# Four heads' convolution kernels interleaved in DRAM, read back as Toeplitz rows of all heads

## What was changed

The four heads' values of one lag now lie side by side, in `k_f`, in DRAM and in `t_raw`, `t_hi` and `t_lo`. A row of two halves replaces the rows by head: two reads of 512 KB (256 lags of four heads, 4 KB for each partition) instead of four of 256 KB. ScalarE and VectorE split a half in two pieces of two heads each. TensorE loads the blocks of one head with every fourth element; its 48 matmuls run in another order, all heads' first half ahead of their second. The filler while the rows are read goes from 22 to 20 matmuls. `t_raw` gets a place of its own.

```diff
-TOEPLITZ = [(h, slice(0, L)) for h in range(HPC)]
+PIECES = [slice(0, L // 2), slice(L // 2, L)]
+PAIRS = [slice(0, HPC // 2), slice(HPC // 2, HPC)]
+TOEPLITZ = [(at, pair) for at in PIECES for pair in PAIRS]
...
-BUSY_WRITE, BUSY_READ, BUSY_MASK = 11, 22, 8
+BUSY_WRITE, BUSY_READ, BUSY_MASK = 11, 20, 8
...
-    kern = nc.dram_tensor("kern", [COPIES * HPC, KROW], F32, kind="Internal").ap()
+    kern = nc.dram_tensor("kern", [COPIES, KROW * HPC], F32, kind="Internal").ap()
...
-        t_raw = early.enter_context(nc.sbuf_tensor("t_raw", [P, HPC, L], F32))
-    with ExitStack() as early:
-        t_lo = early.enter_context(nc.sbuf_tensor("t_lo", [P, HPC, L], F32R))
-        t_hi = early.enter_context(nc.sbuf_tensor("t_hi", [P, HPC, L], F32R))
+        t_lo = early.enter_context(nc.sbuf_tensor("t_lo", [P, L, HPC], F32R))
+        t_hi = early.enter_context(nc.sbuf_tensor("t_hi", [P, L, HPC], F32R))
...
+    with ExitStack() as shifted:
+        t_raw = shifted.enter_context(nc.sbuf_tensor("t_raw", [P, L, HPC], F32))
...
-            sp.dma_start(kern[:, P - 1:KROW].rearrange("h (a b) -> a h b", b=NB),
-                         k_f[:].rearrange("a r (h b) -> a (r h) b", b=NB)).then_inc(kern_in, 16)
+            sp.dma_start(kern[:, (P - 1) * HPC:].rearrange("r (a x) -> a r x", x=NB * HPC), k_f[:]).then_inc(kern_in, 16)
...
-            for i, (h, at) in enumerate(TOEPLITZ):
-                sp.dma_start(t_raw[:, h, at], bass.AP(tensor=kern.tensor, offset=h * KROW + at.start,
-                                                      ap=[[COPIES, P // COPIES], [HPC * KROW + 1, COPIES], [1, at.stop - at.start]])).then_inc(in_t[i], 16)
-            for i in range(len(TOEPLITZ)):
+            for i, at in enumerate(PIECES):
+                shifted_rows = bass.AP(tensor=kern.tensor, offset=at.start * HPC,
+                                       ap=[[COPIES * HPC, P // COPIES], [(KROW + 1) * HPC, COPIES], [1, (at.stop - at.start) * HPC]])
+                sp.dma_start(t_raw[:, at].rearrange("p q h -> p (q h)"), shifted_rows).then_inc(in_t[i], 16)
+            for i in range(len(PIECES)):
                 sp.wait_ge(in_t[i], 16)
...
-            pk = PK[0:NA, 0:HPC * NB].rearrange("a (h b) -> a h b", b=NB)
+            pk = PK[0:NA, 0:HPC * NB].rearrange("a (b h) -> a h b", h=HPC)
...
+            def lag_blocks(h, i, blocks_of_t, inputs):
+                sums = CONV[h][:, 0:KB * BATCH].rearrange("p (k b) -> p k b", b=BATCH)
+                for d in range(i * KB // 2, (i + 1) * KB // 2):
+                    for x in inputs:
+                        last = pe.matmul(sums[:, d:KB], blocks_of_t[:, block(d), h], x[:, 0:KB - d, h],
+                                         start=(d == 0 and x is a_hi4 and blocks_of_t is t_hi),
+                                         stop=(d == KB - 1 and blocks_of_t is t_lo), skip_group_check=True)
+                return last
+
+            for g in range(len(PAIRS)):
+                heads = range(HPC)[PAIRS[g]]
+                pe.wait_ge(t_high, g + 1)
+                for h in heads:
+                    lag_blocks(h, 0, t_hi, (a_hi4, a_lo4))
+                pe.wait_ge(t_low, g + 1)
+                for h in heads:
+                    lag_blocks(h, 0, t_lo, (a_hi4,))
             for h in range(HPC):
-                sums = CONV[h][:, 0:KB * BATCH].rearrange("p (k b) -> p k b", b=BATCH)
-                ...
-                for d in range(KB):
-                    lag_block(d, t_hi, a_hi4, t_high)
-                    lag_block(d, t_hi, a_lo4, t_high)
-                for d in range(KB):
-                    last = lag_block(d, t_lo, a_hi4, t_low, d == KB - 1)
-                last.then_inc(conv_done, 1)
+                if h % (HPC // 2) == 0:
+                    pe.wait_ge(t_low, len(PAIRS) + h // (HPC // 2) + 1)
+                lag_blocks(h, 1, t_hi, (a_hi4, a_lo4))
+                lag_blocks(h, 1, t_lo, (a_hi4,)).then_inc(conv_done, 1)
...
-                h, at = TOEPLITZ[i]
-                act.wait_ge(in_t[i], 16)
-                act.activation(t_hi[:, h, at], t_raw[:, h, at], ACT.Copy).then_inc(t_high, 1)
+                at, pair = TOEPLITZ[i]
+                act.wait_ge(in_t[i // len(PAIRS)], 16)
+                act.activation(t_hi[:, at, pair], t_raw[:, at, pair], ACT.Copy).then_inc(t_high, 1)
...
-            toeplitz_low(0)
-            toeplitz_low(1)
+            for i in range(len(TOEPLITZ)):
+                toeplitz_low(i)
             after(n_mask)
             mask(0)
-            toeplitz_low(2)
             mask(1)
-            toeplitz_low(3)
```

More of the change, by code:

```diff
@@ L150, in build @@
         marg = tables.enter_context(nc.sbuf_tensor("marg", [P, HPC * NG + HPC], F32))
-        k_f = tables.enter_context(nc.sbuf_tensor("k_f", [NA, COPIES, HPC * NB], F32))
+        k_f = tables.enter_context(nc.sbuf_tensor("k_f", [NA, COPIES, NB * HPC], F32))
+        zeros = tables.enter_context(nc.sbuf_tensor("zeros", [COPIES, (P - 1) * HPC], F32))
     w_t = sb("w_t", [P, KB, L])
@@ L180, in build @@
     drow, dm, onehot = sb("drow", [1, HPC]), sb("dm", [1, HPC, NB]), sb("onehot", [1, NA])
-    zeros = sb("zeros", [COPIES * HPC, P - 1])
     len_i, len_f, cmask = sb("len_i", [P, BATCH], I32), sb("len_f", [P, BATCH]), sb("cmask", [P, KB, BATCH])
     with ExitStack() as early:
-        t_raw = early.enter_context(nc.sbuf_tensor("t_raw", [P, HPC, L], F32))
-    with ExitStack() as early:
-        t_lo = early.enter_context(nc.sbuf_tensor("t_lo", [P, HPC, L], F32R))
-        t_hi = early.enter_context(nc.sbuf_tensor("t_hi", [P, HPC, L], F32R))
+        t_lo = early.enter_context(nc.sbuf_tensor("t_lo", [P, L, HPC], F32R))
+        t_hi = early.enter_context(nc.sbuf_tensor("t_hi", [P, L, HPC], F32R))
     v_f = sb("v_f", [P, TB, L])
@@ L220, in build @@
     in_w = [sem(f"in_w{i}") for i in range(RING)]
-    in_t = [sem(f"in_t{i}") for i in range(len(TOEPLITZ))]
+    in_t = [sem(f"in_t{i}") for i in range(len(PIECES))]
     kern_zero, kern_in, out_done = sem("kern_zero"), sem("kern_in"), sem("out_done")
@@ L303, in _ @@
             sp.wait_ge(consts_set, 1)
-            sp.dma_start(kern[:, 0:P - 1], zeros[:]).then_inc(kern_zero, 16)
+            sp.dma_start(kern[:, 0:(P - 1) * HPC], zeros[:]).then_inc(kern_zero, 16)
             sp.dma_start(len_i[:], bass.AP(tensor=length.tensor, offset=0, ap=[[0, P], [1, BATCH]])).then_inc(in_len, 16)
             sp.wait_ge(kf_ready, 1)
-            sp.dma_start(kern[:, P - 1:KROW].rearrange("h (a b) -> a h b", b=NB),
-                         k_f[:].rearrange("a r (h b) -> a (r h) b", b=NB)).then_inc(kern_in, 16)
+            sp.dma_start(kern[:, (P - 1) * HPC:].rearrange("r (a x) -> a r x", x=NB * HPC), k_f[:]).then_inc(kern_in, 16)
             sp.wait_ge(kern_zero, 16)
             sp.wait_ge(kern_in, 16)
-            for i, (h, at) in enumerate(TOEPLITZ):
-                sp.dma_start(t_raw[:, h, at], bass.AP(tensor=kern.tensor, offset=h * KROW + at.start,
-                                                      ap=[[COPIES, P // COPIES], [HPC * KROW + 1, COPIES], [1, at.stop - at.start]])).then_inc(in_t[i], 16)
-            for i in range(len(TOEPLITZ)):
+            for i, at in enumerate(PIECES):
[3 more added lines that the diff above has]
+            for i in range(len(PIECES)):
                 sp.wait_ge(in_t[i], 16)
@@ L431, in _ @@
             pe.wait_ge(xr_lo, 1)
-            arrivals = {(h, at.start): i + 1 for i, (h, at) in enumerate(TOEPLITZ)}
-            for h in range(HPC):
-                sums = CONV[h][:, 0:KB * BATCH].rearrange("p (k b) -> p k b", b=BATCH)
[L436 to L440, removed]
-                for d in range(KB):
-                    lag_block(d, t_hi, a_hi4, t_high)
-                    lag_block(d, t_hi, a_lo4, t_high)
-                for d in range(KB):
-                    last = lag_block(d, t_lo, a_hi4, t_low, d == KB - 1)
-                last.then_inc(conv_done, 1)
+            def lag_blocks(h, i, blocks_of_t, inputs):
[14 more added lines that the diff above has]
+                    lag_blocks(h, 0, t_lo, (a_hi4,))
+            for h in range(HPC):
+                if h % (HPC // 2) == 0:
+                    pe.wait_ge(t_low, len(PAIRS) + h // (HPC // 2) + 1)
+                lag_blocks(h, 1, t_hi, (a_hi4, a_lo4))
+                lag_blocks(h, 1, t_lo, (a_hi4,)).then_inc(conv_done, 1)
             def gate_up(n, c, mv_hi, mv_lo, halves=None):
@@ L684, in _ @@
             high_part(BY_ACT, 0)
-            for i in range(HPC):
+            for i in range(len(TOEPLITZ)):
                 toeplitz_high(i)
@@ L997, in toeplitz_low @@
             def toeplitz_low(i):
-                h, at = TOEPLITZ[i]
+                at, pair = TOEPLITZ[i]
                 dve.wait_ge(t_high, i + 1)
-                dve.tensor_tensor(t_lo[:, h, at], t_raw[:, h, at], t_hi[:, h, at].bitcast(F32), ALU.subtract).then_inc(t_low, 1)
```

(1 more changed line is left out.)

## What the kernel has to compute

```python
def _get_kernel(log_dt, C, log_A_real, A_imag, length):
    ...
    P = dtA[:, :, None] * jnp.arange(length, dtype=jnp.float32)
    K = 2.0 * jnp.einsum('hn,hnl->hl', Ct, jnp.exp(P)).real
    return K
...
y = jnp.fft.irfft(uf * kf[None], n=n)[..., :Lq]      # y = K * u, causal, per head
y = y + u * D[:, None]
return y * mask[:, None, :]
...
x = x + _L0_ffn_ref(_L0_cond_ref(x, ...), ...)       # gate/up, silu, down: 512 -> 1792 -> 512
x = x + _L1_ffn_ref(_L1_cond_ref(x, ...), ...)       # a second one, 1376 wide with LoRA, then a 512 x 512 layer
```

## Where the time went without the edit

| | before |
|---|---|
| time, median of 3 runs | 177.93 us (177.71 to 179.31) |
| the profiled execution: its own time / its span | 178.44 us / 176.7 us (slowest core; the cores 173.8 to 176.7) |
| granted TensorE clock, mean of each core | 0.994 to 1.000 |
| TensorE matmuls busy | 166.4 us, 94% of the span |
| VectorE / ScalarE busy | 128.0 us, 72% / 110.4 us, 63% |
| DMA: moved / packets | 30.00 MB / 6372 |
| issue to landing, us: `kern<-k_f` / `t_raw<-kern` (x4, 256 KB each) | 2.0 / 5.5 (median) |

### Profiler output for the unedited kernel

How to read it: one execution, slowest core, us unless ns; L and a number is a source line. 1 busy time by engine, 2 the same in 40 slices (tenths; PEclk the granted TensorE clock), 3 DMA queues, 4 the chain that set the end, 5 groups by cost and what they waited for, 6 DMA issues and landing times.

```text
span 176.7 us, 3755 instructions; the slowest of 8 cores (173.8 to 176.7 us)
## 1 busy us (share of the span) xinstructions
PE 166.4 (94%) x1261; PEld 151.2 (86%) x1262; DVE 128.0 (72%) x256; ACT 110.4 (63%) x228; POOL 5.8 (3%) x30
## 2 busy tenths in 40 slices
PE   6768998999999999999999999999999999999980
PEld 1223498999999999999999999999999999998770
DVE  3789676878999997963699966696666677104584
ACT  3549455688599999977484775516654856315172
POOL 3540000000000000000000000000000000000000
PEclk9999999999999999999999999999999999999999
DMA  2572819999965557787299999635730000000003
GB/s 27 127 301 66 213 22 278 273 314 319 361 208 182 178 184 237 267 267 271 69 313 284 269 336 344 244 98 221 265 127 0 4 0 0 0 0 2 4 0 119
DMA packets 6372, 30.00 MB, mean 170 GB/s; under 512 B 1362, under 2 KB 1618, under 8 KB 4690
## 3 DMA queue, kind: packets, MB, share of 16 engines
q1 hardware_dynamic: 5922, 27.67, 49.4%
q10 hardware_dynamic: 432, 2.10, 3.4%
HBM read 29.22 MB, written 0.54 MB: 169 GB/s over the span
## 4 chain that ended last, share of the span: by engine, by line
PE 68%; DMA 11%; DVE 8%; issue 5%; ACT 4%; SPq 1%; DVEq 0%; ACTq 0%
PE bank L395 23%; PE bank L397 23%; PE bank L396 23%; DMA w_raw<-w 5%; DMA t_raw<-kern 4%; DVE w_raw L862 2%; DVE w_low L871 1%; DMA kern<-k_f 1%; SPq L313 1%; DMA par_sb<-par 1%; ACT w_raw L620 1%; DVE exp_f L821 1%; ACT y_b L799 1%; ACT v_f L793 0%; DVE exp_mag_f L821 0%
## 5 line engine op out<-in xcount | busy, mean ns | idle before, releaser
L871 DVE TENSOR_TENSOR w_low<-w_raw,w_high 128x512 fp32r<-128x512 f32 (+3 forms) x53 | 58.4, 1115 | 12.5 <-ACT w_high L637 12.2
L637 ACT ACTIVATE w_high<-w_raw 128x512 fp32r<-128x512 f32 (+3 forms) x53 | 50.0, 967 | 5.0 <-DVE w_raw L862 3.1
L395 PE MATMUL bank<-y_hi,w_high 128*128 128x256 f32 x112 | 31.7, 283 | 0.6 <-DVE y_lo L1015 0.5
L397 PE MATMUL bank<-y_hi,w_low 128*128 128x256 f32 x112 | 31.5, 281 | 0.0
L396 PE MATMUL bank<-y_lo,w_high 128*128 128x256 f32 x112 | 31.5, 281 | 0.0
L395 PE MATMUL bank<-a_hi,w_high 128*128 128x256 f32 x104 | 29.3, 281 | 0.0
L397 PE MATMUL bank<-a_hi,w_low 128*128 128x256 f32 x104 | 29.2, 281 | 0.0
L396 PE MATMUL bank<-a_lo,w_high 128*128 128x256 f32 x104 | 29.2, 280 | 0.0
L698 ACT ACTIVATE h_hi<-act_f 128x256 fp32r<-128x256 f32 x25 | 10.3, 412 | 21.2 <-DVE act_f L1045 21.2
L395 PEld LDWEIGHTS bank<-y_hi,w_high 128*128 128x128 f32 x112 | 21.1, 189 | 1.0 <-issue 1.0
L397 PE MATMUL bank<-h_hi,w_low 128*128 128x256 f32 x78 | 21.9, 281 | 0.0
(11 more groups left out here) (176 smaller groups left out, 288.3 us busy)
## 6 DMA issues: line engine op xcount, KB each, us to landing
w_raw<-w SPq DMA_DIRECT2D x11, 1152.0 KB, 7.8
w_raw<-w SPq DMA_DIRECT2D x12, 768.0 KB, 8.6
w_raw<-w ACTq DMA_DIRECT2D x2, 768.0 KB, 10.8
t_raw<-kern SPq DMA_DIRECT2D x4, 256.0 KB, 5.5
w_raw<-wa SPq DMA_DIRECT2D x1, 1024.0 KB, 6.2
w_t<-wq SPq DMA_DIRECT2D x1, 1024.0 KB, 14.7
x_r<-x_rev ACTq DMA_DIRECT2D x1, 512.0 KB, 6.3
x_n<-x_nat SPq DMA_DIRECT2D x1, 512.0 KB, 17.0
```

The lines of the kernel that those rows point to most:

```text
L395: pe.matmul(out_ap, st_hi, mv_hi, start=start, stop=False, skip_group_check=True)
L397: return pe.matmul(out_ap, st_lo, mv_hi, start=False, stop=stop, skip_group_check=True)
L637: act.activation(high(n, cols), raw(n, cols), ACT.Copy).then_inc(w_hi_done[part], 1)
L871: dve.tensor_tensor(low(n, cols), raw(n, cols), high(n, cols).bitcast(F32), ALU.subtract).then_inc(w_lo_done[part], 1)
```

## Measured

The edit cost 4.6% of the run time.

The kernel after takes 186.54 us (median of 4 runs, 186.04 to 186.73) against 178.19 us before (median of 4, the profiled execution among them): a ratio of 1.0455, 95% interval 1.0399 to 1.0511. It is 8.4 us slower. The profiled execution took 186.68 us, its span on the slowest core (core 3) is 184.9 us.

A forecast was written before the change was run, and what follows sets the result against it. The prediction took TensorE to bound the kernel, so the start of its first gate/up matmul counts. Gains of 0.3 (store), 0.2 (convolution order) and about 0.1 us sum to 0.6 us, giving 177.3 us, range 175.6 to 180.2.

The forecast's parts named there:

- The time hangs on when the first gate/up matmul can start: TensorE, from its first gate/up matmul at 28.43 us: busy practically without a gap, so that matmul's start is what counts.
- The convolution stays at 0.12 us a matmul and gains 0.2 us from the new order: Convolution on TensorE: 48 matmuls, 0.12 us each with hardly a wait; the new order takes out perhaps 0.2 us.
- its rival: Convolution's weight loads of every fourth element take twice as long: 5.8 us more, about 183 us; chance 0.2.
- The first Toeplitz piece lands where it did, within half a microsecond: First Toeplitz read, now 512 KB instead of 256: expected where it was relative to the store, within half a microsecond.
- The store of the rows lands 0.3 us sooner: Store of the kernel rows, 2.0 us to landing: 32 runs of 512 bytes instead of 128 of 128; 0.3 us off, guessed.
- The reads end 1 to 2 us sooner, and that buys little: Toeplitz reads, 256 packets instead of 512: end 1 to 2 us sooner; earlier weights buy little, as TensorE was already busy.
- The 0.1 us that the prediction's sum adds: Last term of the predicted gain: about 0.1 us, added to 0.3 and 0.2 with no source named.
- The masking behind the convolution stays at its length: Masking between convolution and first gate/up matmul: stays at 1.48 us, as heads still end one by one.

## Review

### Why the prediction was wrong

It said 177.3 us, hardly faster, and the kernel takes 186.54 us, 8.4 us more than before. The main cause is the weight load of every fourth element. A load of 128 x 128 takes 333 ns (median) instead of 192, the 48 matmuls of the convolution start some 0.235 us apart instead of 0.12, and the convolution lasts 11.4 us instead of 5.9 (mean of the cores). The kernel before with the interleaved `t_hi` and `t_lo` alone, its reads and order untouched, took 184.73 us against 178.33, so 6.4 us come from the strided access with what it brings about. From the other side, the change with its reads and order but loads of every second element took 180.33 us, 6.2 us less than with every fourth.

Point by point:

- *The time hangs on when the first gate/up matmul can start.* This held: behind it TensorE is idle for 0.6 to 0.7 us in both kernels in the mean of the cores, and 6.9 of the 7.7 us by which the span grew are its later start.
- *The convolution stays at 0.12 us a matmul and gains 0.2 us from the new order.* This is the step that failed: the convolution grew by 5.6 us. No row that the prediction read had a load with a step, so 0.12 us was carried over to an access that had not been measured. The prediction priced slow loads as its rival ("48 times 0.12 us more is 5.8 us, so about 183 us") with a chance of 0.2. The rival had the mechanism and, for the convolution, nearly the size; its 183 us still fell 3.5 us short, by the late start, the fillers and the matmuls at half clock below. The Trainium skill, "SBUF — State Buffer", on the port swizzle ("Door 1"), says that consecutive accesses need at least two hits in a 16-byte line for full bandwidth. The measurements agree: one element in 16 bytes costs 333 ns a load, two cost 197, four 192. The same note of the Trainium skill gives 4 as the free stride of fp32 elements; here a step of 4 was the slow one. The gain of 0.2 us did not show: in the new order, with loads of every second element, the convolution took 5.85 us at full clock, against 5.87 before in the mean.
- *The first Toeplitz piece lands where it did, within half a microsecond.* From the first read's issue to ScalarE's first split there were 4.0 us before and 4.9 after (mean of the cores). The convolution starts 0.9 us later. The first read is twice as large: its half of the rows had landed at 20.8 us, and half of them had landed at 21.1 us before, with the second of the four reads, but the first quarter alone at 19.7. So the bytes did not come later; the first piece is bigger. Whether packets or the interleaving have a part in it was not tried apart.
- *The store of the rows lands 0.3 us sooner.* It did not: it took 1.9 us instead of 2.0 on the slowest core of each kernel, but 2.1 instead of 2.0 in the mean of the cores, and the first read was issued no earlier (15.9 against 15.8 us).
- *The reads end 1 to 2 us sooner, and that buys little.* This held: the last read landed at 22.2 us instead of 23.4 in the mean (on the slowest cores SyncE went on to the weights at 22.53 instead of 24.34), and TensorE, with those 0.6 to 0.7 us of idle time in both kernels, had no use for it. The 0.1 us that the prediction's sum adds without naming a source did not show.
- *The masking behind the convolution stays at its length.* It grew by 0.4 us. The eight fillers behind the convolution were the cause: at half clock they took 2.06 us instead of 1.19, and on all eight cores the first gate/up matmul started right behind them, with no idle time. With the change's order but loads of every second element the fillers ran at full clock, and the stretch still took 1.8 us: the heads then end 0.7 us apart instead of some 1.4, and the first gate/up matmul waited 0.77 us for the last masked sums.
- *The clock* was not in the sum. It was 1.00 there before and fell to 0.50, 1.2 of 2.4 GHz, on every core. That the strided access is enough for it is shown by the kernel before with `t_hi` and `t_lo` interleaved, reads and order untouched: it fell on all cores, on one behind 6.00 of 6.00 busy us. The first gate/up matmuls then run 0.213 us apart instead of 0.118. In the means, the first gate/up comes 6.9 us later and the span is 7.7 us longer. The clock stays at half for 1.9 us behind that matmul (mean of the cores); at these rates that costs 0.86 us by estimate, about all of the 0.9 between them. The clock was not varied alone, so this share is worked out and not shown.

The sum over the means: 0.9 (late start) + 5.6 (convolution) + 0.4 (up to the first gate/up) + 0.9 (behind it) is, before rounding, 7.7 us of span. The slowest core also lies further above the mean, 1.7 us instead of 1.2, which makes the 8.2 us between the two profiled executions; the medians differ by 8.4.

### What to carry to other kernels

Before a layout is changed to make a transfer's packets longer, price the new access on every engine that reads or writes the tile: here the last rows landed 1.2 us earlier, which nothing waited for, and 48 weight loads on the critical path took 1.7 times as long. If data must be interleaved, keep at least two neighbours of 4 bytes in each 16 for whoever reads: so kept, a load took 197 ns against 192. An engine that is busy for 100% of a stretch can be at half its rate: count the instructions in it.

### What the runs showed of the hardware

- The step of 16 bytes costs ScalarE and VectorE as well. Reading every fourth element of `t_raw`, a piece of 128 x 512 took 1.14 us instead of 0.63 on ScalarE and 1.10 instead of 0.69 on VectorE. Writing every fourth element of `t_hi` took ScalarE 1.14 us, too; VectorE took 1.11 us where it read every fourth of `t_hi` and wrote every fourth of `t_lo`, which were not tried apart. Pieces of two neighbours in every 16 bytes took 0.67 and 0.69.
- The strided loads do not get slower when the clock falls: in the kernel before with `t_hi` and `t_lo` interleaved, core 1 ran 27 matmuls in the 6 us with a mean clock of 0.65 and 28 in the 6 us at 0.50, and in the change a strided load took 311 to 337 ns on core 3 over both levels. Consecutive loads took 330 ns in the median at 0.50 (the fillers behind the convolution, same core) against 189 at full clock before. So the two costs hardly add up: at 0.50 the matmuls start 0.24 us apart with the step and 0.21 without, at full clock 0.23 and 0.12.
- The clock fell in two ways. Under the strided loads it fell on all cores, idle time or not. With loads of consecutive or of every second element it fell, in the profiled executions, on four cores whose TensorE had stood still for 1.8 to 2.3 us ahead of the convolution; three others kept 1.00 after 1.8 to 2.2 us, and none fell once eight more fillers closed that time in the kernel with loads of every second element. What decides between them stays open.
